# A relational graph network on one core: one register per message tile instead of two, one-hots made a tile ahead, counting a half tile later, and the power of the degrees moved

## The edit

In `msg_add` the two registers (first group, second group) become one: the sums of two neighbouring groups are addressed from the first, and the base is limited to one lane less so that there is always a second group. The register is loaded between the two row adds of the tile in whose step it is used. ACT's `message` makes the one-hot of the next tile. The counting starts and ends one half tile later. The power of the degrees is issued in front of the wait for the scattered records.

```diff
-COUNT_FROM, COUNT_TO = 150, 216
+COUNT_FROM, COUNT_TO = 151, 217
...
-        GROUP = small("GROUP", [1, 3, NTRI], I32)
+        GROUP = small("GROUP", [1, 2, NTRI], I32)
...
                 for b in range(2):
                     scatter_half(i, b, i == 0)
+            pool.wait_ge(deg_ready, 1)
+            nc.gpsimd.tensor_tensor(DINV[:, :], DEG[:, :], MINUS_HALF[:, :], ALU.pow).then_inc(dinv_ready, 1)
             for b in range(2):
                 pool.wait_ge(scattered[b], 16 * RING * turns)
             pool.dma_start(REC[:, :, :].rearrange("p t f -> p (t f)"),
...
-            pool.wait_ge(deg_ready, 1)
-            nc.gpsimd.tensor_tensor(DINV[:, :], DEG[:, :], MINUS_HALF[:, :], ALU.pow).then_inc(dinv_ready, 1)
...
             def message(tri, run):
-                msg_hot(tri, run)
                 if tri == 0:
+                    msg_hot(0, run)
                     scale_row(0, run)
                 if tri + 1 < NTRI:
+                    msg_hot(tri + 1, run)
                     scale_row(tri + 1, run)
                 msg_high(tri, run)
...
-                link(V.tensor_scalar(BASE[:, :], PM[:, 3, WINDOWS_AT:WINDOWS_AT + NTRI], 1.0, float(NPAD - P), ALU.subtract, ALU.min))
+                link(V.tensor_scalar(BASE[:, :], PM[:, 3, WINDOWS_AT:WINDOWS_AT + NTRI], 1.0, float(NPAD - P - 1), ALU.subtract, ALU.min))
...
-                link(V.tensor_scalar(GROUP[:, 2, :], BASE_I[0:1, :], float(NT), None, ALU.mult))
+                link(V.tensor_scalar(GROUP[:, 1, :], BASE_I[0:1, :], float(NT), None, ALU.mult))
                 link(V.tensor_scalar(BASE_I[:, :], BASE_I[:, :], P - 1, None, ALU.bitwise_and))
-                link(V.tensor_scalar(GROUP[:, 1, :], GROUP[:, 0, :], float(NT - 1), -2.0, ALU.is_equal, ALU.mult))
-                link(V.scalar_tensor_tensor(GROUP[:, 1, :], GROUP[:, 0, :], 1.0, GROUP[:, 1, :], ALU.add, ALU.add))
...
-            def msg_add(tri, run):
-                part = [dve.value_load(GROUP[0:1, m, tri:tri + 1], min_val=0, max_val=NT - 1) for m in range(2)]
+            def first_part(tri):
+                return dve.value_load(GROUP[0:1, 0, tri:tri + 1], min_val=0, max_val=NT - 2)
+
+            def msg_add(tri, run, part):
                 dve.wait_ge(tri_done, tri + (run * NTRI + 1))
                 for m in range(2):
-                    acc = U[:, bass.ds(part[m], 1), :].rearrange("p a n -> p (a n)")
+                    acc = U[:, bass.ds(part, 2), :][:, m, :]
                     last = V.scalar_tensor_tensor(acc, PM[:, tri % SLOTS, :], MASK[:, m, tri:tri + 1], acc, ALU.mult, ALU.add)
...
                 add_row(tri, 1, run)
+                done = tri - (SLOTS - 1)
+                part = first_part(done) if done >= 0 else None
                 for e in range(2, PER):
                     add_row(tri, e, run)
-                if tri >= SLOTS - 1:
-                    msg_add(tri - (SLOTS - 1), run)
+                if done >= 0:
+                    msg_add(done, run, part)
                 msg_low(tri, run)
 
             def last_adds(run):
                 for tri in range(NTRI - (SLOTS - 1), NTRI):
-                    msg_add(tri, run)
+                    msg_add(tri, run, first_part(tri))
```

More of the change, by code:

```diff
@@ L1566, in count_add @@
             def count_add(tri):
-                at = dve.value_load(GROUP[0:1, 2, tri:tri + 1], min_val=0, max_val=(NPAD - P) * NT)
+                at = dve.value_load(GROUP[0:1, 1, tri:tri + 1], min_val=0, max_val=(NPAD - P - 1) * NT)
                 dve.wait_ge(cells_taken, tri + 1)
```

## The program it belongs to

```python
# layer 0: relational convolution and gate
out = x @ root + bias
for r in range(8):
    mask = (edge_type == r)
    sums = segment_sum(x[src] * mask[:, None], dst, N)
    cnt  = segment_sum(mask, dst, N)
    out += (sums / max(cnt, 1)[:, None]) @ weight[r]
z = concat([out, x], 1) @ w_gate + b_gate
x = layernorm(x + tanh(out) * z + x * (1 - z))
# layer 1: GCN convolution with self loops
deg  = segment_sum(1, dst_with_loops, N)
norm = deg[src]**-0.5 * deg[dst]**-0.5
x = layernorm(x + relu(segment_sum((x @ W)[src] * norm, dst) + b))
```

## The kernel as it stood

| | us |
|---|---|
| median of 3 runs | 1665.6 |
| profiled execution | 1669.05 |
| its span, first to last instruction | 1667.1 |
| TensorE busy in it | 1598.4 (96%) |
| DVE busy | 1172.7 (70%) |
| GpSimd busy | 788.4 (47%) |
| ACT busy | 560.0 (34%) |
| mean granted TensorE clock | 0.987 |

### Profiler output for the unedited kernel

How to read it: one execution, slowest core, us unless ns; L and a number is a source line. 1 busy time by engine, 2 the same in 40 slices (tenths; PEclk the granted TensorE clock), 3 DMA queues, 4 the chain that set the end, 5 groups by cost and what they waited for, 6 DMA issues and landing times.

```text
span 1667.1 us, 23557 instructions
## 1 busy us (share of the span) xinstructions
PE 1598.4 (96%) x7833; PEld 1287.9 (77%) x7833; DVE 1172.7 (70%) x1797; ACT 560.0 (34%) x1061; POOL 788.4 (47%) x815
## 2 busy tenths in 40 slices
PE   8999999999999999999999999999999988999996
PEld 7888888888867777787777777777777766887875
DVE  4856655656365665558888885788888868877687
ACT  3211121111123332345555553555555542121000
POOL 1000777777765665456666662766666500000000
PEclk9999999999999999999999999999999999999998
DMA  6322445444312112367787753777878566665633
GB/s 231 111 83 101 109 106 143 103 123 119 95 50 83 64 64 70 142 208 232 221 246 216 235 162 136 248 231 222 249 228 286 197 233 213 223 227 216 254 133 114
DMA packets 122443, 280.34 MB, mean 168 GB/s; under 512 B 22786, under 2 KB 24050, under 8 KB 122192
## 3 DMA queue, kind: packets, MB, share of 16 engines
q0 software_dynamic: 38576, 104.18, 22.2%
q1 hardware_dynamic: 46912, 98.19, 18.9%
q10 hardware_dynamic: 36832, 76.44, 12.2%
HBM read 211.02 MB, written 83.10 MB: 176 GB/s over the span
## 4 chain that ended last, share of the span: by engine, by line
PE 48%; DVE 21%; issue 14%; POOL 6%; DVEq 5%; DMA 4%; ACT 1%; SPq 0%; ACTq 0%; POOLq 0%
PE PG L796 33%; PE PG L991 5%; POOL records L668 5%; DVE WORK L1604 5%; DVEq L1600 4%; DVE RAW L1590 3%; DVE WORK L1590 3%; PE PM L809 3%; DVE WLO L1334 3%; PE PG L964 2%; PE PG L899 1%; DVE STATS L1729 1%; DMA WORK<-y,REC 1%; DVE WORK L1872 1%; DMA WRAW<-in_L_gnn_weight_dram 1%
## 5 line engine op out<-in xcount | busy, mean ns | idle before, releaser
L796 PE MATMUL PG<-WHI,XHI 128*128 128x512 f32 x1600 | 636.9, 398 | 0.9 <-DVE WLO L1334 0.8
L796 PE MATMUL PG<-WHI,XLO 128*128 128x512 f32 x1600 | 625.7, 391 | 0.0
L796 PE MATMUL PG<-WLO,XHI 128*128 128x512 f32 x1600 | 625.5, 391 | 0.0
L796 PEld LDWEIGHTS PG<-WHI,XHI 128*128 128x128 f32 x1600 | 301.9, 189 | 66.3 <-DVE WLO L1334 2.2
L796 PEld LDWEIGHTS PG<-WHI,XLO 128*128 128x128 f32 x1600 | 301.6, 188 | 65.3
L796 PEld LDWEIGHTS PG<-WLO,XHI 128*128 128x128 f32 x1600 | 302.1, 189 | 60.8
L729 POOL DMA_INDIRECT RAW<-y,REC x188 | 200.6, 1067 | 110.7 <-issue 48.6
L1107 ACT ACTIVATE STAGE<-PG 128x512 f32<-128x512 f32 x200 | 118.1, 591 | 399.3 <-PE PG L796 399.3
L668 POOL DMA_INDIRECT records<-RREC,IDX x160 | 210.9, 1318 | 61.0 <-issue 43.7
L729 POOL DMA_INDIRECT WORK<-y,REC x184 | 194.8, 1059 | 89.1 <-issue 35.3
L1604 DVE SCALAR_TENSOR_TENSOR WORK<-PM,MASK,WORK 128x512 f32 x248 | 174.8, 746 | 84.0 <-issue 67.3
(11 more groups left out here) (281 smaller groups left out, 2191.2 us busy)
## 6 DMA issues: line engine op xcount, KB each, us to landing
y<-STAGE ACTq DMA_DIRECT2D x220, 256.0 KB, 3.1
WRAW<-in_L_gnn_weight_dram SPq DMA_DIRECT2D x128, 256.0 KB, 3.3
EDGE_ROWS<-edge_rows POOLq DMA_DIRECT2D x10, 1000.0 KB, 6.1
WRAW<-in_L_gnn_w_gate_dram SPq DMA_DIRECT2D x32, 256.0 KB, 5.0
WORK<-y SPq DMA_DIRECT2D x15, 512.0 KB, 4.4
WORK<-x SPq DMA_DIRECT2D x10, 512.0 KB, 4.7
WORK<-in_x_dram SPq DMA_DIRECT2D x9, 512.0 KB, 3.9
XROWS<-in_x_dram SPq DMA_DIRECT2D x9, 512.0 KB
```

The source lines that it names most:

```text
L796: last = pe.matmul(PG[:, bank, :], lhs[:, k, t * P:(t + 1) * P], rhs[:, j % 2, k, :], start=(k == 0 and n == 0), stop=(k == KT - 1 and n = ...
```

## A guess before measuring

DVE was taken to set TensorE's pace in the messages. 18.0 + 9.5 + 5.5 + 6.7 + 10.5 = 50.2, rounded to 49, took the profiled 1669.05 to 1620; 3.45 above the median, so 1617 us; range 1605 to 1638.

## Measured

Run time went down by 3.0%.

The changed kernel takes 1615.75 us (1614.41 to 1616.57, 4 runs) against 1665.47 (1664.16 to 1665.66, 4 runs) for the one before: ratio 0.9702, 95% interval 0.9686 to 0.9719, 49.7 us. The forecast was 1617.0. The profiled execution took 1614.41, its span is 1612.5.

What follows compares the result with a forecast made beforehand.

Steps and rivals of the forecast that it cites:

- Step 1: Messages of both stretches: one register loaded between the row adds closes DVE's 0.64 us gap; gains 18.0 and 9.5 us.
- late gathers: Messages: GpSimd's gathers, at 95% of TensorE's tile time, might come late; 2.7 us left in run 0, 1.7 in Run 1.
- the first rival: Messages: gathers set the pace at 4.5 us a tile with late rows, giving back 13 us: 1630; 17%.
- The sign that I had named for this rival: Messages: ACT's row scale waiting for gathers in many tiles would show that gathers set the pace; no size given.
- The second rival: Messages: the register load does not hide, 0.19 us a tile instead of 0.64; gain 30 us, 1636; 8%.
- Step 2: ACT's messages: the one-hot made a tile ahead is worth 0, because TensorE waits for the low part too; bounds -1 to +1 us.
- Step 3: Before the messages: counting a half tile later and power before the wait shorten TensorE's stop and spare its clock; 5.5 us.
- The wait of about 1 us at the first count: Start of counting: TensorE would come at 463.0 and still wait 1 us; named as a sign of being right.
- Step 4: Between the two stretches: run 0's sums are stored earlier, so Run 1's first message neither stops nor slows TensorE; 6.7 us.
- my 1021.4: End of run 0: predicted time of issuing the store of its sums, 5.9 us earlier than the profiled 1027.28.
- Step 5: Upper gate, 1281 on: DVE and TensorE nearly even, about 1.7 us stay at line 899; gain 10.5 of 15.6 us.
- the transfers behind: After the upper gate: an allowance for later transfers, for which the summed gain of 50.2 us was rounded to 49.

Runs made afterwards that it cites:

- run 0: Not a follow-up: the first of the kernel's two stretches of messages; its window was 288.6 us in the kernel before, and it takes 261.8 in the whole change.
- one_behind: The kernel before with one register instead of two, loaded in the old place behind the second row add: 1622.63 us, ratio 0.9736.
- two_between: The kernel before with both registers kept, but both loads moved between the row adds: 1623.93 us, ratio 0.9750.
- hot_only: The kernel before with only ACT's one-hot made a tile ahead: 1664.14 us, ratio 0.9999.
- count_pow: The kernel before with the counting one half tile later and the power in front of the records' wait: ratio 1.0008.
- Run 1: Not a follow-up: the second of the kernel's two stretches of messages; up to 1281 its window was 230.0 us in the kernel before.

## Review

### Why the prediction was right, step by step

**Step 1, the register part (18.0 + 9.5): right, and a little small.** Mechanism and size of the gap, 0.64 to 0, are in the timeline. Run 0 gave back 21.1 us, all that I had counted as lost (20.7); I had left 2.7 and 1.7 for late gathers. The late gathers are there. Waits of ACT from 731 to 995:

```profile
ACT RAW L1126 <- DMA RAW<-y,REC: 31.9, 21, 3.9
ACT WORK L1126 <- DMA WORK<-y,REC: 26.0, 20, 3.5
```

41 waits and 57.9 us, against 16 and 18.6 before. DVE's lead of two half tiles swallowed every one of them, though one is longer than TensorE's half tile. That is also the answer to the first rival: GpSimd does press, but TensorE does not wait for it. The sign that I had named for this rival, row scales waiting in many tiles, came without the loss, so it was no sign of it. Its price had a slip as well: 4.5 us a tile against 4.32 is 0.18 and not 0.13, so 16 us and 1633, still in the range. The second rival fell with the 0.85 between the row adds. My working put the single load under the first row add; *one_behind* shows that within a tile the single register was enough, and *two_between* that the move was.

**Step 2, the one-hot (0): right,** by *hot_only*.

**Step 3, counting and power (5.5): wrong.** The step that failed is the first sentence of its working: the earlier trace rows were read as the kernel's state, and they were one execution's. The 5.3 us between the two profiles up to the first message look like a confirmation; *count_pow* shows that they are none. The wait of about 1 us at the first count, which I had named as a sign, did not come either: in the changed kernel it starts at 464.06 without one. Much of the lateness was subtracted twice, as a step and in the 3.45 us from the profiled execution to the median: the stages without it, 21.1 + 2.5 + 24.4 + 1.3 = 49.3, agree with the 49.7 of the medians.

**Step 4, between the runs (6.7): mis-sized, about 4.9.** 2.2 came from the shorter stop (4.06 to 1.87) and 2.7 from the clock (below). I had two of three last adds done with the last message. In the trace the first begins at 991.43, behind a weight slice, and each following one waits 0.78 for its bare load; the store leaves 4.4 us after the end of the last message (997.52 against 992.73 + 0.39), where my 1021.4 meant 1.8. I had also left out the slice that DVE does before the copy.

**Step 5, the upper gate (10.5 of 15.6): too small over the steps, too large at the last stop.** Run 1 as a whole gave 24.4, of which 2.7 are the clock; 21.7 stand against the 9.5 of step 1 plus the 8.2 of this step that lay ahead of its last stop (10.5 less 4.0 - 1.7 for the stop itself). At line 899 3.44 us stayed where I had 1.7: I took the gate's rows as the bound (1354.83), but in the changed kernel the last adds and first sum, which end only at 1303.3, are.

The forecast was 1.2 us off because the errors cancelled: steps 1 and 5 were 5.4 too small (21.1 + 21.7 + 0.6 at the last stop, against 27.5 + 10.5), the untouched rest gave 0.7, and steps 3 and 4 were 5.5 and 1.8 too large; 50.2 so becomes 49.0. I had also taken 50.2 down to 49 for the transfers behind, a term that no run shows. The mechanism that carries the gain was right, and the closeness of the number was luck.

### What to carry to other kernels

A scalar-register load on DVE's own queue cost next to nothing here while an operation of DVE ahead of it still ran, and 0.6 to 0.8 us where a wait for the adds ahead of it stood in between; look for it in the loop's tail too, not only in its body. Once the bounding engine has caught up with TensorE (261.8 to 262.2 us in run 0 for every variant of the register part), further savings on it buy nothing, so stop there and look at the next stage. Before a stop that occurs once in a profile is put into a sum, check whether what it waits for arrives at the same time in another execution; and if the profiled execution is above the median, that stop may be the reason.

### What was not expected of the hardware

- TensorE's clock behind a stop. Windows of 5 us from the first matmul after it, in the kernel before (stop 4.06) and in the changed one (1.87 at 1022, 3.44 at 1307):

```profile
1050.90:1055.90 5.00, 4.94 (x12) 3.91 (x13) 3.78 (x6) 3.01 (x6) 4.08 (x4) 0.50 0.67 193
```

```profile
1021.90:1026.90 5.00, 4.87 (x21) 4.05 (x22) 3.78 (x7) 3.59 (x7) 3.82 (x4) 1.00 0.62 169
1307.00:1312.00 5.00, 4.89 (x17) 3.90 (x17) 0.65 (x2) 0.00 (x0) 0.00 (x0) 0.66 1.03 407
```

  A granted clock of 0.50 is the lower of its two levels of 1.2 and 2.4 GHz, 1.00 the higher. Behind 4.87 us in *two_between* it was 0.54. Halving a stop from 4.06 to 1.87 so gave 4.9 us, not 2.2.
- The records' scatters in the stretch from 300 to 470, 84 to 86 of the same instructions, had means of 1293 to 1295 ns in 12 executions and of 1310 and 1337 in two. A scatter beside DVE's operation on 125x2000 fp16 elements ended 1.06 us behind it, so that its length, 1.8 or 3.2 us, hung on which of the two engines came first.
- The rows of node tile 1, 512 KB, took 10.1 us from issue to use with the DMA engines at 0.92 and 9.9 with them at 0.68.
